# One block of cross attention, FFT mixing and top-1 experts: GpSimd's masking of step 0 moved ahead of a VectorE row, matmuls of ones in the gate's waits, and the first gather in halves

### What does this kernel compute?

```python
x = x + xattn(_layernorm(x), ctx, ctx, mask, ...)      # 32 batches, 32 queries, 257 keys, 16 heads of 32
x = x + attn(_layernorm(x), Wq, bq, Wk, bk, Wv, bv)    # bind and unbind by rfft / irfft over 512
x = x + ffn(_layernorm(x), W1, W2, Wg, bg)
...
def xattn(query, key, value, mask, ...):
    Q, K, V = query @ Wq.T + bq, key @ Wk.T + bk, value @ Wv.T + bv       # split in heads
    scores = einsum('bhqd,bhkd->bhqk', Q, K) / sqrt(DK)
    weights = softmax(where(mask == 0, -inf, scores))
    return einsum('bhqk,bhkd->bhqd', weights, V) ... @ Wo.T + bo
...
def ffn(x, W1, W2, Wg, bg):                            # 1024 tokens, D 512, H 2048, 8 experts
    logits = xf @ Wg + bg
    one_hot = jax.nn.one_hot(argmax(logits), e)
    h = gelu(einsum('td,edh->eth', xf, W1), approximate=True)
    y = einsum('eth,ehd->etd', h, W2)
    return einsum('etd,te->td', y, one_hot)
```

### What was edited?

The change has four parts.

1. On GpSimd, `queries_of(0)` starts once the high halves of the last keys are there (`last_hi`), and waits for their low halves (`last_lo`) only ahead of its second half, where that wait already stood. On VectorE, the low half of a bias row (one partition, 1,024 elements) moves from ahead of step 0's first scores to behind their maxima and one `query_lo`.
2. On TensorE, four matmuls of ones (128 x 512 columns, into a bank that nothing reads then) stand between the logits and the rank, and five between the counts and the first gather.
3. The first gather's high half runs over the tiles 0 to 3 as soon as the first half of `perm` is written, then over 4 to 7; the low half follows, chunk by chunk.
4. On VectorE, all four chunks are copied to `xs` one behind the other, then the second `perm` (`slots(own_rank)`) is written, and piece 5 of the weights is split behind it. Before, piece 5 stood between chunks 1 and 2.

```diff
@@ gpsimd
             pool.wait_ge(s["q_hi"], KC)
-            pool.wait_ge(s["last_lo"], 2)
+            pool.wait_ge(s["last_hi"], 2)
             queries_of(0)
@@ vector, first_step
                 lo(ab[1], ab_sd, SW, ab[0]).then_inc(s["ab_split"], 1)
-                dve.wait_ge(s["bv_hi"], 2)
-                rows = slice(2 * B, 2 * B + 1)
-                own = vl_cur[rows].rearrange("p (b c) x -> p b c x", b=PB)
-                lo(own, bv_stage[rows].unsqueeze(1).broadcast_to((1, PB, KC, P)), SX, own).then_inc(s["bv_lo"], 1)
                 dve.wait_ge(s["vlast_stored"], 2 * KC * 16)
                 for j in range(KC):
                     scores(0, j)
                 maxima(0, 0)
                 query_lo(4)
+                dve.wait_ge(s["bv_hi"], 2)
+                rows = slice(2 * B, 2 * B + 1)
+                own = vl_cur[rows].rearrange("p (b c) x -> p b c x", b=PB)
+                lo(own, bv_stage[rows].unsqueeze(1).broadcast_to((1, PB, KC, P)), SX, own).then_inc(s["bv_lo"], 1)
@@ vector, round_
                     piece_lo(0, 4)
-                    first_gathered(0)
-                    first_gathered(1)
+                    for c in range(KC):
+                        first_gathered(c)
+                    slots(own_rank)
                     piece_lo(0, 5)
-                    first_gathered(2)
-                    first_gathered(3)
-                    slots(own_rank)
@@ tensor
             last.then_inc(s["logits_ps"], 1)
+
+            def keep_clock(times):
+
+                for _ in range(times):
+                    m.matmul(BF[:].rearrange("p (c x) -> p c x", c=KC), ones16,
+                             ones16.unsqueeze(1).broadcast_to((P, KC, P)), start=True, stop=True)
+
+            keep_clock(WAIT_FILLERS[0])
             pe.wait_ge(s["onehot_done"], 1)
...
             def first_gather():
 
-                pe.wait_ge(s["perm_done"], 2)
+                keep_clock(WAIT_FILLERS[1])
+
+                def gather(c, z, ts):
+
+                    for t in ts:
+                        last = m.matmul(FIRST_BANKS[c][:, z * CAP:(z + 1) * CAP], l2_tile(z, t)[:, c * P:(c + 1) * P],
+                                        perm[:, t, :], start=(t == 0), stop=(t == NT - 1))
+                    return last
+
+                for half in range(2):
+                    pe.wait_ge(s["perm_done"], 1 + half)
+                    for c in range(KC):
+                        gather(c, 0, range(half * HT, (half + 1) * HT))
                 for c in range(KC):
-                    for z in range(2):
-                        last = product(FIRST_BANKS[c][:, z * CAP:(z + 1) * CAP],
-                                       [(l2_tile(z, t)[:, c * P:(c + 1) * P], perm[:, t, :]) for t in range(NT)])
-                    last.then_inc(s["first_ps"], 1)
+                    gather(c, 1, range(NT)).then_inc(s["first_ps"], 1)
@@ constants
+WAIT_FILLERS = (4, 5)
```

### What did one profiled run look like?

How to read it: one execution, slowest core, us unless ns; L and a number is a source line. 1 busy time by engine, 2 the same in 40 slices (tenths; PEclk the granted TensorE clock), 3 DMA queues, 4 the chain that set the end, 5 groups by cost and what they waited for, 6 DMA issues and landing times.

```text
span 807.3 us, 22183 instructions
## 1 busy us (share of the span) xinstructions
PE 775.0 (96%) x8851; PEld 460.1 (57%) x8851; DVE 624.6 (77%) x990; ACT 471.0 (58%) x847; POOL 242.6 (30%) x413
## 2 busy tenths in 40 slices
PE   8989999999999999999999999995999999999995
PEld 3445545555445555455557544554967866876783
DVE  4977888879788888787768668788778788778860
ACT  4546666656665565665547133238568758857960
POOL 0235234433354433344430200012153241331220
PEclk9999999999999999999999999996999999999998
DMA  8324453344413345323523511104899988998500
GB/s 306 140 64 109 106 155 94 80 107 108 94 41 93 94 107 134 64 71 106 122 55 57 209 53 53 53 0 137 287 386 415 405 348 290 350 350 301 230 31 15
DMA packets 94901, 125.56 MB, mean 156 GB/s; under 512 B 76352, under 2 KB 79168, under 8 KB 83956
## 3 DMA queue, kind: packets, MB, share of 16 engines
q1 hardware_dynamic: 92260, 117.65, 45.6%
q0 software_dynamic: 2576, 7.02, 2.4%
HBM read 100.47 MB, written 6.88 MB: 133 GB/s over the span
## 4 chain that ended last, share of the span: by engine, by line
PE 81%; DVE 11%; ACT 3%; DMA 2%; issue 1%; POOL 1%; SPq 1%; POOLq 0%; DVEq 0%; ACTq 0%
PE bank L1474 60%; PE bank L1852 10%; PE bank L1643 4%; DVE arena L933 3%; PE bank L1824 3%; PE bank L1609 3%; ACT arena L695 2%; DVE arena L989 1%; DMA arena<-arena 1%; DMA arena<-in_wv_t 1%; DVE arena L995 1%; ACT arena L662 1%; PE bank L1811 1%; DVE arena L948 1%; DVE arena L965 1%
## 5 line engine op out<-in xcount | busy, mean ns | idle before, releaser
L1474 PE MATMUL bank<-arena 128*128 128x160 f16 (+8 forms) x3944 | 562.9, 303 | 8.2 <-DVE arena L1366 2.0
L1474 PEld LDWEIGHTS bank<-arena 128*128 128x128 f16 (+2 forms) x3944 | 322.4, 100 | 236.6 <-issue 13.8
L662 ACT ACTIVATE arena<-arena 128x256 f16<-128x256 f32 (+5 forms) x302 | 254.1, 889 | 21.8 <-PE bank L1824 7.9
L933 DVE SCALAR_TENSOR_TENSOR arena<-arena 128x2048 f16<-128x2048 f32 (+4 forms) x102 | 200.5, 1987 | 37.5 <-ACT arena L662 34.6
L662 ACT ACTIVATE arena<-bank 128x512 f16<-128x512 f32 x175 | 100.1, 584 | 144.4 <-PE bank L1474 110.6
L933 DVE SCALAR_TENSOR_TENSOR arena<-bank,arena 128x512 f16<-128x512 f32 x174 | 116.8, 682 | 44.4 <-ACT arena L662 40.8
L1852 PE MATMUL bank<-arena 128*128 128x512 f16 x384 | 86.6, 379 | 0.0
L695 ACT ACTIVATE arena<-arena 128x257 f32<-128x257 f32 x128 | 63.5, 498 | 21.9 <-DVE arena L997 21.9
L528 POOL TENSOR_TENSOR arena<-arena 32x1024 f16<-32x1024 f32 (+1 forms) x16 | 34.1, 2132 | 140.1 <-PE bank L1643 139.9
L1852 PEld LDWEIGHTS bank<-arena 128*128 128x128 f16 x384 | 36.1, 98 | 41.1
L545 POOL COPY arena<-arena 32x256 f16 (+1 forms) x128 | 50.3, 393 | 24.0 <-DVE arena L933 11.8
(11 more groups left out here) (112 smaller groups left out, 486.1 us busy)
## 6 DMA issues: line engine op xcount, KB each, us to landing
arena<-in_w SPq DMA_DIRECT2D x64, 1024.0 KB, 6.8
arena<-in_ctx_t SPq DMA_DIRECT2D x15, 1024.0 KB, 5.4
arena<-in_awt SPq DMA_DIRECT2D x3, 1024.0 KB, 7.1
l_dram<-arena SPq DMA_DIRECT2D x4, 512.0 KB, 4.4
x_dram<-arena SPq DMA_DIRECT2D x1, 2048.0 KB, 13.7
arena<-in_wk_t SPq DMA_DIRECT2D x4, 256.0 KB, 4.8
arena<-in_ctx_t SPq DMA_DIRECT2D x4, 256.0 KB, 6.8
arena<-in_wv_t SPq DMA_DIRECT2D x1, 1024.0 KB, 8.2
```

The costliest lines, as they stand in the source:

```text
L662: return a.activation(dst, src, ACT.Copy, scale=scale)
L933: return v.scalar_tensor_tensor(dst, src, scale, h, ALU.mult, ALU.subtract)
L1474: last = m.matmul(out_ap, w, x, start=(n == 0), stop=(n == len(pairs) - 1))
```

### How fast was the old version?

| what | before |
|---|---|
| median of three runs | 804.28 us |
| the profiled execution: time, span | 809.27 us, 807.3 us |
| granted TensorE clock, mean | 0.983 |
| TensorE busy | 775.0 us (96%) |
| VectorE busy | 624.6 us (77%) |
| ScalarE busy | 471.0 us (58%) |
| GpSimd busy | 242.6 us (30%) |
| chain that ended last: TensorE, VectorE | 81%, 11% |

### Faster or slower?

The kernel needs nearly the same time, 0.34% less.

The kernel takes 801.93 us (median of 8 runs, 799.85 to 802.62), against 804.44 us before (8 runs, 803.01 to 805.64). The ratio is 0.9966 with a 95% interval of 0.9956 to 0.9977. That is 2.7 us less by the ratio and 2.5 us by the medians, where 5.4 us had been forecast. The time lies within the forecast range of 796.5 to 802.5 us; the gain is half of the one forecast.

The account below looks back on a forecast made before the run. The prediction took TensorE, 96% busy with 81% of the chain of waits, to bound the kernel. Net 2.6 us at step 0 and 2.8 us at the gate made 5.4 us less: 798.9 us, range 796.5 to 802.5 us.

Parts of the forecast that it names:

- Step 0's scores at about 49.6 us, 2.0 us less.: Step 0 on TensorE: scores start at about 49.6 us, when the query projection ends, instead of 51.56 us; 2.0 us less.
- Twelve query matmuls at full clock again, most of 1.7 us back.: Step 0, behind TensorE's gap: twelve query matmuls took 4.45 us against 2.75 us before it; most of 1.7 us comes back.
- About 1 us is lost again to the bias row and the transposes, net 2.6 us at step 0: Step 0: bias row ahead of the second scores and just-in-time transposed weights for step 1 lose about 1 us; net 2.6 us.
- Expert 0 starts 2.8 us sooner.: Gate: gather takes some 4.1 us instead of 6.08 us, one 0.5 us copy follows; expert 0 starts near 569.8 us, 2.8 us less.
- the earlier start of up to 0.7 us: Gate: the gather begins up to 0.7 us sooner, on the first half of the slots.
- The experts are bound by TensorE, so this stays.: Experts behind expert 0: bound by TensorE, so the gate's 2.8 us gain stays to the end.

### Why 2.7 us and not 5.4 us

**Main cause.** Nearly all of the measured gain is the gate's: with the matmuls of ones, the split gather and the copies alone the kernel took 802.08 us, ratio 0.9968 (0.9956 to 0.9979), against 0.9966 for the whole change. In the traces expert 0 starts 2.45 us sooner after the gate's first row on VectorE. The part at step 0 gave nothing that the times show: alone it took 804.26 us, ratio 1.0002 (0.9991 to 1.0014). It made TensorE's scores 1.7 us early, but their reader, VectorE, couldn't begin before 51.88 us (4.35 us idle), since it writes the scores over a small buffer, that of the last values' halves, whose eight stores to DRAM were still under way. Before the change these stores had landed at 52.10 us and VectorE began at 52.22 us, when TensorE's scores came, so no wait showed them. With that buffer in its own place on top of the change the kernel took 800.11 us, ratio 0.9946 (0.9928 to 0.9965), 2.0 us below the gate's part alone on the same chip, by the medians; the same place without the change gave 1.0002 (0.9992 to 1.0012).

**"Step 0's scores at about 49.6 us, 2.0 us less."** Right for TensorE: 49.66 us, 1.7 us less when both traces are read from the same landmark, ScalarE's row for the queries ahead of step 0's scores. VectorE, which reads them, began only 0.1 us sooner.

**"Twelve query matmuls at full clock again, most of 1.7 us back."** In the two traces compared this came true (2.76 us for the twelve matmuls), but the premise was too general. In one trace of the old order of work (only the stores' buffer moved) the clock stayed at 1.00 through the same gap of 2.08 us, and the twelve took 2.76 us. The 1.7 us were read from one execution and are lost only in some. In that trace step 1's attention came 27.27 us after the landmark, against 27.93 us with the change and 28.97 us in the trace of before: where the clock holds, step 0's part may well cost 0.7 us, and where it falls it saves 1.0 us. That such a mixture makes the 1.0002 is argued from single traces, not counted; the kernel before does spread more (801.74 to 806.23 us in 27 runs) than with step 0's part alone (803.30 to 804.89 us in 11).

**"About 1 us is lost again to the bias row and the transposes, net 2.6 us at step 0": the step that failed.** It followed TensorE and counted 1 us for the bias row and the transposes; VectorE's wait for the stores is not in it. In the traces TensorE was 3.4 us ahead at the second scores, near the 3.7 us that the first two steps add up to, and lost 2.3 us of it again, not 1 us. The transposes had no part in this: they had landed near 71.2 us, 0.7 us ahead of step 1's attention, and the only stop ahead of it was for a bank that VectorE had to empty. Two things hold VectorE: the stores until 51.88 us, and the row, 1.22 us, moved out of a wait in which it cost nothing to a place between the scores. TensorE gave most of its lead back in a stop of 1.92 us in step 1; 1.0 us was left against the profiled kernel before, where 2.6 us had been forecast. With the row put back ahead of the first scores the stop was 0.39 us, and attention 0.78 us sooner after the landmark; with the buffer in its own place the stop was 0.96 us, and attention 1.20 us sooner. The two weren't tried together.

The Trainium skill, in "DMA: Bandwidth & Descriptors", section "Anatomy of one DMA — SWDGE (gpsimd) path", says that a transfer's fixed cost, about 2 us, is mostly the confirmation that its last byte has landed, and that HBM, the chip's DRAM, is the heaviest target. This trace has 1.4 us from issue to landing for each 8 KB store, on SyncE's queue and not on that path, and the eight issues, 0.42 us each, one behind the other, make the larger part of the 4.6 us from the first issue to the last landing.

**"Expert 0 starts 2.8 us sooner."** Right in kind and nearly in size: 2.45 us in the whole change, 2.91 us with the gate's part alone. The forecast's 569.8 us is the old start of the gather, 565.19 us, with 4.1 us for the gather and 0.5 us for a copy; the earlier start of up to 0.7 us, which it names, is not in the sum. In the trace the start was only 0.18 us earlier, the gather took 4.59 us, and the wait behind it was 0.59 us in place of 1.37 us. Without the matmuls of ones expert 0 started 1.46 us later and the kernel took 802.67 us, ratio 0.9984 (0.9972 to 0.9996), so they seem to pay for themselves although they run 0.7 us past the first half of the slots; the intervals of the two kernels overlap slightly. What the forecast left out is that the clock's return moves: from the start of the steady matmuls it took 3.1 to 6.0 us over the traces, so the gather took 4.59 us in three of the traces with ones, and 5.38 us in the fourth (bias row put back). Expert 0 started 8.7 to 9.2 us after the gate's first row in the three and 10.1 us in the fourth, against 11.6 to 12.2 us in the three traces of the old gate.

**"The experts are bound by TensorE, so this stays."** Mostly. Expert 0 to the last result took 219.7 to 221.1 us in all traces but that of the kernel before (224.3 us); with the change, and with the buffer moved on top of it, a stop of 1.23 us stands in expert 1, where the traces of either part alone have 0.4 us at most in one piece and that with the bias row put back has none. The two with the long stop took 221.1 us, about 0.8 us more than those of the change without ones and of the buffer alone (220.2 us). Its cause is open.

### What carries over to other kernels?

Before a producer is made earlier, read what else its reader waits for: a wait that ends at the same time as the one you remove does not show in the profile, and can become the new limit at once, as here (52.10 us beside 52.22 us). The wait list of the program shows it, here a buffer shared with stores still under way. An operation that sits in another wait costs nothing there, and moving it out of the way can put it onto the path, as the bias row's 1.22 us. A cost of the clock that is read from one trace should be looked for in a second one before it is counted.

### What did the runs show of the hardware that was not expected?

The clock came back not at a fixed time after the work began. At the gate, from the start of steady matmuls (the first of ones, or the gather where there are none) to the granted clock of 1.00 it took about 3.1 us in the kernel before and in that with the gate's part alone, 3.3 us with the stores' buffer in its own place, 4.0 us in the whole change, 4.2 us with step 0's part alone and also without the ones, 5.0 us in the kernel before with that buffer moved, and 6.0 us with the bias row put back. Each figure is from one execution. The gather's length follows them: without ones it took 6.08 us in the kernel before, 6.59 us with step 0's part alone, 6.61 us with the change but for the ones, and 6.97 us with the buffer's place alone. In step 0 a gap of 2.08 to 2.09 us was followed by twelve matmuls of 4.45 us in the kernel before and 4.04 us with the gate's part alone, at a granted clock down to 0.50, and by the same twelve in 2.76 us, at 1.00, with the buffer's place alone. The Trainium skill, in "TensorE: Matmul & The Clock Gate", section "Part 1: The HAM clock gate", says that the monitor behind the clock runs freely and isn't tied to the kernel's start, so that the number of slow matmuls changes from run to run. The traces agree in so far as the return comes at no fixed time, 3.1 to 6.0 us after the start; how much one and the same kernel varies, no run here shows, since each was profiled once.

GpSimd and VectorE slowed each other in step 0: a copy of 128x8 elements on GpSimd took 1.21 us beside the bias row, and 0.21 us without it, and the row took 1.32 us beside that copy and 1.22 us in its new place; with the row put back beside the masks, the two mask products of the low half took 2.16 us in place of 1.17 us.
